# The v blend of the linear phase on two other engines, the router's selection beside the second projection, softmax outputs turned straight from PSUM

### Which function is being tuned?

```python
x1 = layernorm(x + self_attention(x))            # 16 heads of 16
x2 = layernorm(x1 + cross_attention(x1, ctx))    # 16 heads of 64, output through Wu (1024 x 256)
scores = x2 @ router_w.T                         # 8 experts, the best 2 of a token are used
x3 = layernorm(x2 + experts_top2(x2, scores))
xx = shift(x3) - x3                              # linear phase: each token and the one before it
xk, xv, xr, xg = (x3 + xx * maa for maa in (maa_k, maa_v, maa_r, maa_g))
r, k, v, g = xr @ Wr.T, xk @ Wk.T, xv @ Wv.T, gelu(xg @ Wg.T)
y = group_norm(((r @ k) * decay_weights) @ v)    # by head, within each sequence
x4 = layernorm(x3 + (y * g) @ Wo.T)
x5 = layernorm(x4 + window_attention(x4, ctx))
out = layernorm(x5 + gated_experts(x5))
```

### Which lines change?

In phase_core the copy of a quad's output by ScalarE is gone: VectorE turns the output straight from PSUM, and TensorE's values of the next quad wait for that. In phase_post TensorE makes the router's scores of a block one block later, and VectorE copies them and takes the best; two small arrays (128 x 256 each) go to HBM, x2's transpose no longer does, and phase_moe loads the two arrays and has no router. In phase_rwkv the blend of v is a scaling by ScalarE and an addition by GpSimd in place of two VectorE instructions; the statistics, scales and normalisation of block a stand one step earlier, its transposed copy and difference too; and the start waits for the first seven constants, the other eleven being waited for later.

phase_core, TensorE, VectorE and ScalarE:

```diff
             def wait_values(quad):
                 pe.wait_ge(v_spread, quad // QUADS + 1)
                 pe.wait_ge(t_free, quad * 4 + 6)
-                pe.wait_ge(o_copied, quad + 1)
+                if quad:
+                    pe.wait_ge(turned, quad)
...
             def turn_out(i, s, j):
 
                 n = i * (2 * QUADS) + (s * QUADS + j)
-                dve.wait_ge(o_copied, n + 2)
-                nc.vector.transpose(o_turned[:, j % 2], o_sb[:, j % 2]).then_inc(turned, 1)
+                dve.wait_ge(pv_done, n + 3)
+                nc.vector.transpose(o_turned[:, j % 2], o_ps[:]).then_inc(turned, 1)
                 dve.wait_ge(turned, n + 1)
...
-            def copy_out(quad):
-                act.wait_ge(pv_done, quad + 3)
-                act.wait_ge(o_ready, quad + 1)
-                nc.scalar.activation(o_sb[:, quad % 2], o_ps[:], ACT.Copy).then_inc(o_copied, 1)
...
-                    if p % 2 == 0 and m:
-                        copy_out(m // 2 - 1)
```

phase_post, TensorE, VectorE and ScalarE:

```diff
+            def logits(n):
+                pe.wait_ge(xT_out, n + 2)
+                if n:
+                    pe.wait_ge(lg_out, n)
+                for t in range(TPB):
+                    for k in range(KD):
+                        mm = nc.tensor.matmul(lg_ps[:, t * NE:(t + 1) * NE], xoT[:, n % 2, k, t * P:(t + 1) * P],
+                                              rw[:, k], start=(k == 0), stop=(k == KD - 1))
+                mm.then_inc(lg_done, 1)
...
             def body(i, s, last):
-                if groups and not last:
+                n = i * 2 + s
+                if not last:
                     project(i + s, 1 - s)
-                if x_outT is not None:
-                    pe.wait_ge(normed, i * 2 + (s + 1))
-                    pe.wait_ge(xT_out, i * 2 + (s + 1))
-                    for t in range(TPB):
-                        for k in range(KD):
-                            mm = nc.tensor.transpose(xT_ps[:, k, t * P:(t + 1) * P],
-                                                     xo[:, s, t, k * P:(k + 1) * P], idt[:])
-                    mm.then_inc(xT_done, 1)
-            if groups:
-                project(0, 0)
-            paired(pe, NBLK, body)
+                if n:
+                    logits(n - 1)
+                pe.wait_ge(normed, n + 1)
+                pe.wait_ge(xT_out, n + 1)
+                for t in range(TPB):
+                    for k in range(KD):
+                        mm = nc.tensor.transpose(xT_ps[:, k, t * P:(t + 1) * P],
+                                                 xo[:, s, t, k * P:(k + 1) * P], idt[:])
+                mm.then_inc(xT_done, 1)
+            project(0, 0)
+            for n in range(NBLK):
+                body(n // 2, n % 2, n == NBLK - 1)
+            logits(NBLK - 1)
...
+                if n > 1:
+                    select(n - 2)
+
+            def select(b):
+                dve.wait_ge(lg_done, b + 1)
+                nc.vector.tensor_copy(scores[:, b * TPB:(b + 1) * TPB].rearrange("p t e -> p (t e)"),
+                                      lg_ps[:, 0:TPB * NE]).then_inc(lg_out, 1)
+                dve.wait_ge(lg_out, b + 1)
+                for t in range(b * TPB, (b + 1) * TPB):
+                    op = nc.vector.max(out=top[:, t], in_=scores[:, t])
+                op.then_inc(top_done, 1)
+                dve.wait_ge(top_done, b + 1)
+                for t in range(b * TPB, (b + 1) * TPB):
+                    op = nc.vector.max_index(out=top_i[:, t], in_max=top[:, t], in_values=scores[:, t])
+                op.then_inc(top_i_done, 1)
+
+            for n in range(NBLK):
+                body(n // 2, n % 2, n == NBLK - 1)
+            select(NBLK - 1)
...
-                if x_outT is not None:
-
-
-                    act.wait_ge(xT_done, i * 2 + (s + 1))
-                    for k in range(KD):
-                        op = nc.scalar.activation(xoT[:, s, k], xT_ps[:, k], ACT.Copy)
-                    op.then_inc(xT_out, 1)
-                    wait_apart(act, xT_out, i * 2 + (s + 2), consts, NCONST)
-                    act.dma_start(x_outT[:, tok].rearrange("(k p) n -> p k n", p=P), xoT[:, s])\
-                        .then_inc(stored[s], 16)
+                act.wait_ge(xT_done, i * 2 + (s + 1))
+                for k in range(KD):
+                    op = nc.scalar.activation(xoT[:, s, k], xT_ps[:, k], ACT.Copy)
+                op.then_inc(xT_out, 1)
```

phase_rwkv, the constants, TensorE, VectorE, ScalarE (twice), and GpSimd:

```diff
-            sp.dma_start(pos[:].rearrange("p r t -> p (r t)"), positions).then_inc(consts, 16)
-            sp.dma_start(share[:].rearrange("p r t -> p (r t)"), shares).then_inc(consts, 16)
-            sp.dma_start(idt[:], ident).then_inc(consts, 16)
+            sp.dma_start(pos[:].rearrange("p r t -> p (r t)"), positions).then_inc(first_consts, 16)
+            sp.dma_start(share[:].rearrange("p r t -> p (r t)"), shares).then_inc(first_consts, 16)
+            sp.dma_start(idt[:], ident).then_inc(first_consts, 16)
+            for j in range(4):
+                sp.dma_start(maa[:, j], maas[j].rearrange("a b (k p) -> p (a b k)", p=P),
+                             allow_slow_non_contiguous=True).then_inc(first_consts, 16)
             for j in range(4):
                 sp.dma_start(w[:, j], WT[j].rearrange("(k p) n -> p k n", p=P)).then_inc(consts, 16)
-                sp.dma_start(maa[:, j], maas[j].rearrange("a b (k p) -> p (a b k)", p=P),
-                             allow_slow_non_contiguous=True).then_inc(consts, 16)
             sp.dma_start(dec[:], decay.rearrange("h a -> (h a)").partition_broadcast(P)).then_inc(consts, 16)
             sp.dma_start(u[:], faaaa.rearrange("h a -> (h a)").partition_broadcast(P)).then_inc(consts, 16)
             sp.dma_start(dg, diag).then_inc(consts, 16)
...
             def value(g, half):
                 out = begin("bv", g, half)
-                pe.wait_ge(mixed, 4 * g + 3)
+                pe.wait_ge(mixed_v, g + 1)
...
                 if s == 1 and ok(b):
                     split(b, 0)
                     split(b, 1)
-                    blend(b, 2)
...
+                if s == 3 and ok(a):
+                    statistics(a, r3, summed3, stats3, stats3_done, mv3, mv3_done)
                 if s == 4 and ok(d):
                     dve.wait_ge(groot_done, d + 1)
                     nc.vector.reciprocal(grstd[:], groot[:]).then_inc(grecip_done, 1)
-                if s == 4 and ok(a):
-                    statistics(a, r3, summed3, stats3, stats3_done, mv3, mv3_done)
                 if s == 5 and ok(e):
...
                     high(b, 1)
+                    act.wait_ge(dx_done, b + 1)
+                    act.wait_ge(work_done, unit["br", b, 1] + 1)
+                    for k in range(KD):
+                        op = nc.scalar.activation(mix[:, 0, k].rearrange("p (b n) -> p b n", b=2), dx[:, k], ACT.Copy,
+                                                  scale=maa[:, 2, k:k + 1])
+                    op.then_inc(faded, 1)
...
-                if s == 5 and ok(a):
+                if s == 4 and ok(a):
                     if a >= 4:
                         act.wait_ge(summed4, a - 3)
                     normalise(a, r3, rstd3, shift3, shift3_done, x3[:, a % 4], x3_done)
...
-                if s == 6 and ok(a):
+                if s == 5 and ok(a):
                     for k in range(KD):
                         act.wait_ge(work_done, unit["at", a, k] + 1)
                         if a:
-                            act.wait_ge(mixed, 4 * a)
+                            act.wait_ge(mixed, 3 * a)
+                            act.wait_ge(mixed_v, a)
...
                 if s == 1 and ok(b):
+                    pool.wait_ge(faded, b + 1)
+                    nc.gpsimd.tensor_tensor(mix[:, 0].rearrange("p k (b n) -> p (k b) n", b=2),
+                                            mix[:, 0].rearrange("p k (b n) -> p (k b) n", b=2),
+                                            xT[:, :, :, 1:S + 1].rearrange("p k b n -> p (k b) n"), ALU.add)\
+                        .then_inc(mixed_v, 1)
                     split(b, 0)
...
+                if s == 3 and ok(a):
+                    scales(a, mv3, mv3_done, rstd3, pow3, shift3, shift3_done)
...
-                if s == 4 and ok(a):
-                    scales(a, mv3, mv3_done, rstd3, pow3, shift3, shift3_done)
...
-                if s == 6 and ok(a):
+                if s == 5 and ok(a):
                     for k in range(KD):
                         pool.wait_ge(work_free[bank("at", a, k)], uses("at", a, k))
                     nc.gpsimd.tensor_tensor(dx[:].rearrange("p k b n -> p (k b) n"),
```

phase_moe, the loads, TensorE and VectorE:

```diff
+            sp.dma_start(top[:].rearrange("p t e -> p (t e)"), tops).then_inc(selected, 16)
+            sp.dma_start(top_i[:].rearrange("p t e -> p (t e)"), top_ids).then_inc(selected, 16)
             sp.dma_start(bef[:], before).then_inc(consts, 16)
             sp.dma_start(idt[:], ident).then_inc(consts, 16)
 
-            for b in range(NBLK):
```

(121 more changed lines are left out.)

### What did one profiled run look like?

The page is one execution under the profiler, slowest core; times in us unless marked ns, Lnnn a source line. Parts: engine busy times, 40 slices in busy tenths (PEclk is TensorE's granted clock), DMA queues, the critical chain, the costliest instruction groups (busy, mean ns, idle before and its releaser), DMA issues. The chain is left out here.

```text
span 3173.4 us, 52785 instructions
## 1 busy us (share of the span) xinstructions
PE 2705.2 (85%) x19330; PEld 2003.7 (63%) x19330; DVE 1520.5 (48%) x2919; ACT 1233.7 (39%) x3004; POOL 978.2 (31%) x1436
## 2 busy tenths in 40 slices
PE   8688849999999998785999999458788489996998
PEld 4355537777777776675999999435555367763454
DVE  3577725555455554235000000156786466664666
ACT  2388835554555544001222222133343267771110
POOL 5333314434444443122111111255553323330000
PEclk9899979999999999895999999779998699997999
DMA  6865321111111111655555555357666365522110
GB/s 206 171 124 119 83 91 49 46 54 45 56 49 50 54 45 40 220 196 183 182 183 183 182 183 181 89 117 142 157 151 133 71 128 114 115 49 69 59 41 20
DMA packets 258392, 351.63 MB, mean 111 GB/s; under 512 B 32633, under 2 KB 208769, under 8 KB 248929
## 3 DMA queue, kind: packets, MB, share of 16 engines
q1 hardware_dynamic: 245264, 322.24, 37.9%
q0 software_dynamic: 6480, 17.70, 1.9%
q10 hardware_dynamic: 6400, 8.39, 0.7%
HBM read 250.77 MB, written 97.45 MB: 110 GB/s over the span
## 5 line engine op out<-in xcount | busy, mean ns | idle before, releaser
L1224 POOL TENSOR_TENSOR cross_probs<-cross_probs,cross_rsum 128x1024 f32<-128x1024 f32 x128 | 242.5, 1895 | 470.2 <-DVE cross_rsum L1173 470.2
L2114 PEld LDWEIGHTS moe_hT_ps<-moe_xgT,moe_w 128*128 128x128 f32 x2272 | 267.4, 194 | 5.5 <-issue 2.0
L2114 PE MATMUL moe_hT_ps<-moe_xgT,moe_w 128*128 128x128 f32 x2272 | 267.9, 277 | 1.4 <-ACT moe_xgT L2159 1.4
L2294 DVE COPY moe_y<-moe_y_ps 128x256 f32<-128x256 f32 x71 | 30.1, 425 | 494.0 <-PE moe_y_ps L2125 494.0
L2125 PE MATMUL moe_y_ps<-moe_w,moe_hT 128*128 x1136 | 257.0, 379 | 0.6 <-DVE moe_y L2294 0.6
L2167 ACT ACTIVATE moe_hT<-moe_hT_ps 128x512 f32<-128x512 f32 x142 | 84.9, 598 | 406.7 <-PE moe_hT_ps L2114 406.7
L1096 ACT ACTIVATE cross_probs<-cross_s_ps,cross_nmax 128x256 f32<-128x256 f32 x512 | 235.9, 475 | 3.9 <-DVE cross_nmax L1167 3.9
L2445 PE MATMUL ffn_y_ps<-ffn_w,ffn_xt 128*128 128x512 f32 x512 | 230.1, 599 | 5.3 <-DVE ffn_acc L2595 5.3
L2125 PEld LDWEIGHTS moe_y_ps<-moe_w,moe_hT 128*128 128x128 f32 x1136 | 210.3, 190 | 26.7 <-issue 1.0
L458 DVE TENSOR_REDUCE window_nmax<-window_s_ps 128x4 f32<-128x1024 f32 x128 | 156.7, 1224 | 92.7 <-PE window_s_ps L380 92.6
L2193 POOL DMA_INDIRECT moe_xg<-scratch_x,moe_source x71 | 67.5, 951 | 429.8 <-PE moe_xT_ps L2103 427.5
(11 more groups left out here) (284 smaller groups left out, 5773.0 us busy)
## 6 DMA issues: line engine op xcount, KB each, us to landing
moe_w<-in_w_T SPq DMA_DIRECT2D x79, 1024.0 KB, 5.0
scratch_cross_T<-cross_o_sb SPq DMA_DIRECT2D x128, 128.0 KB, 1.8
post_o<-scratch_cross_T SPq DMA_DIRECT2D x8, 2048.0 KB, 10.2
scratch_qk_parts<-qkv_parts SPq DMA_DIRECT2D x64, 192.0 KB, 2.3
scratch_rwkv_parts<-rwkv_parts SPq DMA_DIRECT2D x64, 192.0 KB, 3.3
scratch_y_sorted<-moe_y SPq DMA_DIRECT2D x71, 128.0 KB, 1.7
self_q<-scratch_qk_parts SPq DMA_DIRECT2D x16, 384.0 KB, 5.2
self_k<-scratch_qk_parts SPq DMA_DIRECT2D x16, 384.0 KB, 7.0
```

What stands on the lines that cost most here:

```text
L1224: nc.gpsimd.tensor_tensor(probs[:, p % 2], probs[:, p % 2], rsum[:, p % 2].unsqueeze(2).broadcast_to([P, 4, S]), ALU.mult)\
L2114: mm = nc.tensor.matmul(hT_ps[:, j % 2, c, f * P:(f + 1) * P], w1[:, j % W1_BUFS, k, (4 * c + f) * P:(4 * c + f + 1) * P], xgT[:, j % 2, k ...
```

### How fast was the old version?

| | us |
|---|---|
| median of 3 runs | 3176.33 (3173.05 to 3176.93) |
| the profiled execution, its own time | 3175.18 |
| its span in the trace | 3173.4 |
| TensorE busy with matmuls | 2705.2 (85%) |
| VectorE busy | 1520.5 (48%) |
| ScalarE busy | 1233.7 (39%) |
| GpSimd busy | 978.2 (31%) |
| the projection's last matmuls, phase_post | 1379.69 to 1415.28 |
| phase_moe up to its first expert matmul | 1425.69 to 1498.79 |
| one block of the linear phase | 49.70 (2159.5 to 2209.2) |

### Faster or slower?

Run time went down by 0.89%.

The changed kernel takes 3146.88 us (median of 5 runs, 3140.72 to 3150.03) where the kernel before, run beside it, takes 3175.45 us (5 runs): a ratio of 0.9911 with a 95% interval of 0.9900 to 0.9922, or 28.6 us less.

| mark in both traces | before, us | after, us | gained since the mark above |
|---|---|---|---|
| first projection matmul of phase_post | 1289.37 | 1290.12 | -0.8 |
| first expert matmul of phase_moe | 1498.79 | 1485.13 | 14.4 |
| first turn of x in the linear phase | 2054.93 | 2035.05 | 6.2 |
| first scores of the window attention | 2543.69 | 2519.93 | 3.9 |
| first matmul of the gated experts | 2867.68 | 2841.29 | 2.6 |

The account below looks back on a forecast made before the run. Phases follow one another, each bounded by what TensorE waits for; TensorE holds up the linear phase. Linear phase 15, its start 5, router 2 and attention nothing sum to 22 us, from 3176 to 3154 us, range 3136 to 3170 us.

Parts of the forecast that it names:

- The router: Router between phase_post and phase_moe: matmuls move into the projection at about 3.4 us a block, transpose wait goes; 2 us gained.
- The linear phase behind its start: Steady blocks of the linear phase: about half of 30.9 us of TensorE waits should come through, 15 us.
- The blend of g: Linear phase: TensorE's 16.9 us of waits for it, behind v's blend on VectorE, should shrink; part of the 15 us.
- The earlier x: Linear phase: x normalised a step earlier shrinks TensorE's 14.0 us of waits in steady blocks; part of the 15 us.
- the next wait in line remains: Linear phase: one reason given for taking only about half of the 30.9 us of waits, 15 us.
- The start of the linear phase: GpSimd's gathers wait 11.0 us for the last constant; with seven of eighteen awaited, about 5 us goes.
- The attention phases: ScalarE's copy buys nothing and the values' new wait has 0.68 us to spare; nothing counted for 128 quads.
- The rival: Attention turn from PSUM outlasts its slack: 128 quads grow 0.25 us each, 32 us, 3186 us; slower by over 0.2%: chance 0.07.

### Why the prediction met the time, and where its steps failed

The prediction was 3154 us, a gain of 22 us, with a range of 3136 to 3170 us; 3146.88 us lies inside. It met the time by luck: two wrong sizes had opposite signs. The main cause of the measured gain is the router: behind it the changed kernel leads by 13.7 of the 26.8 us that the two traced executions differ by, and some 10 of them are TensorE's clock. The prediction gave the router 2 us. The linear phase behind its start was to give 15 us and gave 3.9.

- **The router (predicted 2 us, measured 13.7).** The step that failed is that the router's 27.4 us of matmuls don't vanish but move into the projection, at about 3.4 us a block. It carried the old duration over without asking at which clock it was measured. Before, TensorE waited 5.38 us for the last normalised block and 10.4 us for x2's transpose, the granted clock was 0.50, that is 1.2 GHz, and it stayed there for all 27.45 us. Inside the projection the clock stood at 1.00, and a block's scores took 1.85 us. With the last two blocks, which run behind it, all 128 matmuls take 17.4 us, 10.0 us less. With the scores of all blocks made together behind the projection, and no round trip, they ran at 0.50 for 27.3 us again, and the first expert matmul came 10.2 us later (1495.37 us, not 1485.13). So some 10 of the 13.7 us are the clock, and the other 3.4 us are the round trip and what goes with it, close to the 2 us that were predicted for that. The wait of 10.4 us for the transpose did go, but TensorE's wait between the last score and its next matmul grew from 3.2 to 9.1 us, with the last selection and the two small arrays on their way through HBM. The two levels are those that the Trainium skill names in "TensorE: Matmul & The Clock Gate", Part 1; the traces agree, with 0.50 and 1.00 in these stretches.
- **The blend of g (predicted to shrink, measured unchanged).** The step that failed put TensorE's 16.9 us of waits for it down to the blend of v ahead of it in VectorE's order. After the change they were 16.9 us, and with the blend of v put back on VectorE alone the kernel took 3146.35 us and waited the same 16.9 us. The reason is in VectorE's idle time: it waits for TensorE's scores before it weighs them, and the blend of g comes behind that weighing. The 2.31 us that the blend of v took became idle time there: VectorE waits 4.58 us before the weighing, where a block of before has 2.26 us. VectorE's timeline shows it, first of the kernel before, then of the changed one:

```profile
2212.03 2.31 DVE L1639 SCALAR_TENSOR_TENSOR rwkv_mix<-rwkv_dx,rwkv_maa,rwkv_xT 128x512 f32<-128x512 f32 x2
2216.60 1.82 DVE L1621 TENSOR_TENSOR rwkv_att<-rwkv_t_ps,rwkv_weight 128x768 f32<-128x768 f32 x2 [2.26 <-PE rwkv_t_ps L1529]
```

```profile
2243.81 1.82 DVE L1613 TENSOR_TENSOR rwkv_att<-rwkv_t_ps,rwkv_weight 128x768 f32<-128x768 f32 x2 [4.58 <-PE rwkv_t_ps L1519]
```

- **The earlier x (predicted to bring half of its 14.0 us of waits in the steady blocks, measured nothing there).** The step that failed is that about half of a wait that goes comes through as time. The waits did go, from 14.0 to 0.5 us, but TensorE then stood at the next one: GpSimd made the two parts of x for the next phase, x's difference and the gate's product back to back, 8.3 us from the moment VectorE had handed over, and the projection could only start behind them. This chain was as long in the kernel before, and TensorE's wait for x lay beside it. Its first and last piece there:

```profile
2236.84 1.89 POOL L1905 CAST rwkv_xparts<-rwkv_xrest 128x1024 bf16<-128x1024 f32 x1 [2.03 <-DVE rwkv_xrest L1712]
...
2242.78 2.34 POOL L1919 TENSOR_TENSOR rwkv_zT<-rwkv_zT,rwkv_gT 128x1024 f32<-128x1024 f32 x1
```

Take a block from its first product with the centring matrix to that of the next; the second to the fifth then have both an x to turn and parts to make. In them TensorE's wait for the product grew from 2.7 to 3.2 us before to 3.85 us, new waits of 0.5 us for VectorE stand ahead of the turn of x, and the projection itself took longer, 22.7 us in four blocks in place of 21.3. The four together took 198.17 us before and 198.74 us after. What the phase gained lies outside them: the first whole block, in which there are no parts to make yet, went from 49.73 to 45.97 us and the sixth, which has no next x, from 39.91 to 38.15 us, while the stretch ahead of the first became 1.1 us longer. With x's normalisation put back a step alone, the waits for x rose by 12.9 us, but blocks two to five took 198.59 us and only the first whole one grew, to 48.69 us. With GpSimd's product moved ahead of the parts instead, the kernel took 3136.58 us, another 10.3 us less, and those four blocks 190.62 us. The prediction had named this ("the next wait in line remains"), and then halved the sum instead of looking at which wait that was.
- **The start of the linear phase (predicted 5 us, measured 6.2).** The gathers' wait for constants fell from 11.0 to 4.8 us, and the first turn of x came as much earlier. Here the mechanism and the size held. No run put the constants back, but with x's normalisation put back a step the first wait for x stayed at 31.0 us (30.8 in the changed kernel, 37.1 before), so the earlier normalisation is not what shortened it.
- **The attention phases (predicted 0).** The last values of the self attention start at 411.4 us in the changed kernel and at 411.5 us before, so the missing copy on ScalarE and the turn from PSUM changed nothing there. The rival, that the turn would outlast its slack, needed more than 0.68 us; it grew by 0.01 us. The first projection matmul came 0.8 us later, behind a cross attention that ended 0.4 us later and a wait for constants, now with the router's weights among them, of 26.1 us in place of 25.8. From the window attention to the gated experts the changed kernel gained 2.6 us, 1.2 of it in the wait for the constants of the experts (13.5 to 12.3 us). Whether the missing copy has a part in the rest was not tried.

### What carries over to other kernels?

A duration taken from the profile holds for the clock at which it ran: before moving TensorE's work, read the granted clock of the stretch it comes from and of the stretch it goes to. Here a block of scores cost 3.59 us behind waits, at 0.50, and 1.85 us right behind a projection, at 1.00, and that difference was worth more than the round trip that went. And a wait that disappears is a gain only if nothing else ends at the same place: follow the next engine in line back to where it last stood idle, and count only the difference.

### What did the runs show of the hardware that was not expected?

TensorE counted as busy for 27.3 us without a break, in two kernels, and its granted clock stayed at 0.50 throughout; the same matmuls ran at 1.00 when they came right behind a projection (1.85 us a block). The Trainium skill, "TensorE: Matmul & The Clock Gate", Part 1, says that the throttled state is the default and that activity releases it; in these two stretches the engine was busy from end to end and the clock did not rise. It rose during the first expert matmuls: in the changed kernel their first group of 32 took 6.54 us at a mean granted clock of 0.56, later ones 3.74 us at 1.00.

A short wait can have slower matmuls behind it, and so cost more than its length. In the changed kernel the projection of a block took 3.69 us at a granted clock of 1.00 behind a wait of 1.30 us, and 5.15 to 6.75 us at 0.71 to 0.54 behind waits of 3.85 us. The length of the one wait does not settle it: with the gate's product ahead of the parts, all four waits were 2.12 us, and two projections took 3.69 us at 1.00 and two 5.38 us at 0.68.
